# A gated cross-attention block whose context arrives with its features first

### What does this kernel compute?

```python
def attention(q, c):                          # q = layernorm(x), c = ctx_1024, both (32, 256, 512)
    qh, kh, vh = heads(q @ Wq + bq), heads(c @ Wk + bk), heads(c @ Wv + bv)   # 16 heads of 32
    attn = softmax(qh @ kh.T / sqrt(32), axis=-1)
    return merge(attn @ vh) @ Wo + bo

def ffn(x):                                   # x = layernorm of the new x
    probs = softmax(x @ gate_w.T + gate_b, axis=tokens)
    vals, idx = top_k(probs, 8)               # for each batch and expert: 8 tokens
    merged = sum over the 8 of x[idx] * vals  # one row for each batch and expert
    o = [gelu([merged, 1] @ w1), 1] @ w2      # w1 (32, 513, 2048), w2 (32, 2049, 512)
    return zeros.at[idx].add(o * vals)

x = x + tanh(g_xattn) * attention(layernorm(x), ctx_1024)
x = x + tanh(g_ffn) * ffn(layernorm(x))
```

### Which lines change?

The host program stores `ctx_1024` as (batch, 128 features, 4 chunks, 256 tokens), so that a partition's row of a batch is 4 KB long and has its features on partitions. `ct` has this shape now. The transposes of the context, their semaphore and their places in the order of `M` are gone; VectorE casts and subtracts from `ct` itself, in the same slots. The load of the next context waits for the last subtraction (`cT_lo`) instead of the last transpose. The diff is whole:

```diff
--- before.py
+++ after.py
@@ -148,7 +148,7 @@
         biases_at = merged_at + NG * KC * P
         xt = sh.over("xt", merged_at, [P, TT, D])
         xT = sh.over("xT", merged_at + TT * D, [P, 2, KC, T], F32R)
-        ct = sh.over("ct", biases_at, [P, TT, D])
+        ct = sh.over("ct", biases_at, [P, KC, T])
         cT = sh.over("cT", biases_at + TT * D, [P, 2, KC, T], F32R)
 
         v = sh.over("v", biases_at + TT * D + 2 * KC * T, [P, 2, TT, D])
@@ -304,8 +304,8 @@
         n1_sum, n1_mom, n1_guess, n1_step, n1_out = (sem(n) for n in ("n1_sum", "n1_mom", "n1_guess", "n1_step", "n1_out"))
         n2_sum, n2_mom, n2_guess, n2_step, n2_out = (sem(n) for n in ("n2_sum", "n2_mom", "n2_guess", "n2_step", "n2_out"))
 
-        xT_mm, cT_mm, q_mm, k_mm, v_mm, o_mm, x2T_mm = (
-            sem(n) for n in ("xT_mm", "cT_mm", "q_mm", "k_mm", "v_mm", "o_mm", "x2T_mm"))
+        xT_mm, q_mm, k_mm, v_mm, o_mm, x2T_mm = (
+            sem(n) for n in ("xT_mm", "q_mm", "k_mm", "v_mm", "o_mm", "x2T_mm"))
         xT_hi, xT_lo, cT_hi, cT_lo, q_hi, q_lo, k_hi, k_lo = (
             sem(n) for n in ("xT_hi", "xT_lo", "cT_hi", "cT_lo", "q_hi", "q_lo", "k_hi", "k_lo"))
         v_out, x2_sum, x2T_out = (sem(n) for n in ("v_out", "x2_sum", "x2T_out"))
@@ -360,8 +360,8 @@
                     sp.wait_ge(q_mm, 2 * B)
                     pieces_to(0, 1)
                 if has(b, -2, B - 2):
-                    after(sp, cT_mm, 2 * (b + 2))
-                    load(ct, ctx[b + 2], c_in)
+                    after(sp, cT_lo, 2 * (b + 2))
+                    sp.dma_start(ct[:], ctx[b + 2]).then_inc(c_in, 16)
                 if prep:
                     after(sp, score, H * b + 12)
                     fill_stack(2, q_stack, 0, (0, 1, 0, 1), q_in[2])
@@ -577,6 +577,15 @@
                     nc.vector.tensor_scalar(src[:, t, :], src[:, t, :], tile[:, 12 + 2 * t:13 + 2 * t],
                                             tile[:, 30 + t:31 + t], ALU.subtract, ALU.mult).then_inc(s_out, 1)
 
+            def split_ctx(n, i):
+
+                src = ct[:, 2 * i:2 * i + 2, :].rearrange("p a t -> p (a t)")
+                hi = cT[:, 0, 2 * i:2 * i + 2, :].rearrange("p a t -> p (a t)")
+                nc.vector.tensor_copy(hi, src).then_inc(cT_hi, 1)
+                after(dve, cT_hi, 2 * n + i + 1)
+                nc.vector.tensor_tensor(cT[:, 1, 2 * i:2 * i + 2, :].rearrange("p a t -> p (a t)"), src, hi,
+                                        ALU.subtract).then_inc(cT_lo, 1)
+
             def both_halves(n, i, dst, fill, hi, lo):
 
                 after(dve, fill, 2 * n + i + 1)
@@ -650,7 +659,8 @@
 
                     if s in (2, 6) and prep:
                         after(dve, v_mm, 2 * (b + 1))
-                        both_halves(b + 1, (s - 2) // 4, cT, cT_mm, cT_hi, cT_lo)
+                        after(dve, c_in, 16 * (b + 2))
+                        split_ctx(b + 1, (s - 2) // 4)
                     if s == 6 and k == 1 and fin:
                         add_residual(b - 1, q, 0)
                     if s in (10, 12) and ahead:
@@ -794,17 +804,10 @@
                         if end:
                             after(pe, xT_lo, most(2 * (b + 2), 2 * B))
                         spread(b - 1, 1)
-                    if s == 2 and prep:
-                        after(pe, c_in, 16 * (b + 2))
-                        after(pe, o_scale, 2 * b)
-                        if end:
-                            after(pe, xT_lo, most(2 * (b + 2), 2 * B))
-                        turn_tiles(ct, 0, cT_mm)
                     if s == 3 and routing:
-                        after(pe, cT_lo, most(2 * (b + 1) + 1, 2 * B))
+                        after(pe, o_scale, most(2 * b, 2 * B))
                         if end:
                             after(pe, lg_out, b - 1)
-                            after(pe, o_scale, most(2 * b, 2 * B))
                         after(pe, r_dve, N_RDVE * g)
                         for t in range(TT):
                             last = turn(M[:, P * t:P * t + P], picked[:, P * t:P * t + P], ident[:])
@@ -821,21 +824,14 @@
                         for c in range(KC):
                             last = turn(M[:, P * c:P * c + P], merged[:, P * c:P * c + P], ident[:])
                         last.then_inc(r_mt, 1)
-                    if s == 6 and prep:
-                        after(pe, cT_lo, 2 * (b + 1) + 1)
-                        if k == 1:
+                    if s == 9 and attn:
+                        after(pe, o_scale, 2 * b)
+                        if routing:
                             after(pe, r_mtout, g)
-                        turn_tiles(ct, 1, cT_mm)
-                    if s == 9 and attn:
-                        after(pe, cT_lo, most(2 * (b + 2), 2 * B))
-                        if end:
-                            after(pe, o_scale, 2 * b)
                         spread(b, 0)
                     if s == 10 and ahead:
                         after(pe, n1_out, 2 * (b + 3))
                         after(pe, o_scale, 2 * b + 1)
-                        if end:
-                            after(pe, cT_lo, 2 * (b + 2))
                         turn_tiles(xt, 0, xT_mm)
                     if s == 12 and ahead:
                         after(pe, xT_lo, 2 * (b + 2) + 1)
@@ -1097,6 +1093,8 @@
     nc = bacc.Bacc("TRN2", target_bir_lowering=False, num_devices=1)
     arrays, aps = {}, {}
     for name, a in inputs.items():
+        if name == "ctx_1024":
+            a = np.asarray(a).reshape(B, T, KC, P).transpose(0, 3, 2, 1)
         a = np.ascontiguousarray(a)
         arrays[name + "_in"] = a
         aps[name] = nc.dram_tensor(name + "_in", a.shape, mybir.dt.from_np(a.dtype), kind="ExternalInput").ap()
```

### Where does the old version spend its time?

One profiled execution on the slowest core, in us unless ns is written; L12 is line 12 of the kernel. 1 busy time (PEld: TensorE's weight loads), 2 busy tenths in 40 slices (PEclk: granted clock), 3 DMA queues, 4 the chain that ended last, 5 costly groups with the idle time before them and its releaser, 6 DMA issues. The chain is left out here.

```text
span 2235.9 us, 41247 instructions
## 1 busy us (share of the span) xinstructions
PE 1905.9 (85%) x13886; PEld 1354.5 (61%) x13886; DVE 1241.1 (56%) x2533; ACT 972.7 (44%) x3128; POOL 157.9 (7%) x203
## 2 busy tenths in 40 slices
PE   5999999999999999999999999977666666666663
PEld 4788888878888788877888888852212111111132
DVE  5788778877778678777878777751100000000043
ACT  3666666656666665666666666651000000000000
POOL 1001010010011001101001001100000000000000
PEclk7999999999999999999999999997888788787775
DMA  5655655555455645555555656677999999999999
GB/s 158 145 146 150 144 137 143 145 147 141 123 147 152 155 110 147 158 137 148 125 142 154 152 126 148 184 264 314 422 423 422 422 422 422 422 423 422 422 360 386
DMA packets 130315, 520.32 MB, mean 233 GB/s; under 512 B 25677, under 2 KB 25677, under 8 KB 95022
## 3 DMA queue, kind: packets, MB, share of 16 engines
q1 hardware_dynamic: 109318, 460.68, 63.9%
q0 software_dynamic: 12096, 40.38, 5.3%
q10 hardware_dynamic: 8704, 16.78, 2.0%
HBM read 344.99 MB, written 38.40 MB: 171 GB/s over the span
## 5 line engine op out<-in xcount | busy, mean ns | idle before, releaser
L456 ACT ACTIVATE pr<-S,negmax 128x256 f32<-128x256 f32 x1024 | 476.6, 472 | 504.2 <-DVE negmax L632 444.8
L632 DVE TENSOR_REDUCE negmax<-S 128x2 f32<-128x512 f32 x512 | 350.5, 685 | 197.1 <-PE S L764 194.8
L1052 PE MATMUL OP<-ring,hT 128*32 128x512 f32 x1024 | 179.2, 863 | 158.7 <-DMA ring<-L_ffn_w_in 155.6
L774 PE MATMUL TP<-ident,pr 128*128 128x128 f32 x2048 | 307.0, 272 | 0.2
L774 PEld LDWEIGHTS TP<-ident,pr 128*128 128x128 f32 x2048 | 236.1, 140 | 1.7 <-issue 1.7
L725 PE MATMUL A<-xT,w_q 128*128 128x256 f32 x1536 | 216.7, 291 | 7.2 <-issue 5.7
L725 PE MATMUL A<-cT,w_k 128*128 128x256 f32 x1536 | 216.8, 291 | 2.8 <-DVE cT L585 2.8
L764 PE MATMUL S<-k_stack,q_stack 128*128 128x256 f32 x1024 | 210.1, 287 | 9.1 <-ACT pr L456 4.6
L977 ACT ACTIVATE o<-FP 32x512 f32<-32x512 f32 x32 | 18.8, 586 | 455.9 <-PE FP L1059 455.9
L1007 DVE COPY part<-OP 128x512 f32<-128x512 f32 x32 | 22.1, 691 | 346.9 <-PE OP L1055 346.9
L734 PE MATMUL A<-w_o,oT 128*128 128x512 f32 x768 | 209.4, 408 | 0.6 <-DVE oT L623 0.6
(11 more groups left out here) (126 smaller groups left out, 2345.9 us busy)
## 6 DMA issues: line engine op xcount, KB each, us to landing
ring<-L_ffn_w_in SPq DMA_DIRECT2D x256, 1024.0 KB, 26.3
q_stack<-qk SPq DMA_DIRECT2D x512, 128.0 KB, 2.3
k_stack<-qk SPq DMA_DIRECT2D x512, 128.0 KB, 2.4
xt<-x_in SPq DMA_DIRECT2D x32, 512.0 KB, 3.7
ct<-ctx_in SPq DMA_DIRECT2D x32, 512.0 KB, 3.8
x<-x_in POOLq DMA_DIRECT2D x32, 512.0 KB, 4.9
x_scratch<-x POOLq DMA_DIRECT2D x32, 512.0 KB, 3.0
xr<-x_scratch SPq DMA_DIRECT2D x16, 1024.0 KB, 36.1
```

Source lines behind the costliest of these rows:

```text
L456: last = nc.scalar.activation(pr[:, s % 2, q, :], S[s % 2][:, T * q:T * q + T], ACT.Exp, bias=negmax[:, s % 2, q:q + 1], accum_out=den[:, ...
L632: nc.vector.reduce_max(negmax[:, s % 2, :], S[s % 2][:, :].rearrange("p (q t) -> p q t", q=TT), axis=AX.X, negate=True).then_inc(maxed, 1)
L774: last = turn(TP[hh % 2][:, T * kt + P * qt:T * kt + P * qt + P], pr[:, hh % 2, qt, P * kt:P * kt + P], ident[:])
L1052: last = mm(OP[n][B * c:B * c + B, :], hT[:, n, s, B * c:B * c + B], ring[:, PER * n + KC + c, D * s:D * s + D], start=(s == 0), stop=(s = ...
```

### How long did it take before?

| | before |
|---|---|
| median of 3 runs | 2236.57 us (2234.42 to 2243.31) |
| profiled execution, its time | 2237.48 us |
| profiled execution, its span | 2235.9 us |
| PE busy (matmuls) | 1905.9 us, 85% |
| DVE (VectorE) busy | 1241.1 us, 56% |
| ACT (ScalarE) busy | 972.7 us, 44% |
| transfers | 520.32 MB, mean 233 GB/s |
| `ct<-ctx_in` | x32, 512.0 KB each, 3.8 us to landing |

### What happened to the run time?

New time over old: 0.9886, so faster.

The changed kernel takes 2214.01 us (median of 6 runs, 2208.11 to 2222.72) beside 2239.9 us before (median of 6). The ratio is 0.9886, with a 95% interval of 0.986 to 0.9911: faster by 1.1%, or 25.9 us. The profiled execution took 2214.61 us, with a span of 2213.0 us.

The account below looks back on a forecast made before the run. TensorE was taken to bound the attention stage and transfers the expert stage. Two groups of 0.41 us make 0.82 us a batch, 26 us over 32 batches: 2236.6 - 26 = 2210 us, range 2203 to 2221.

Parts of the forecast that it names:

- TensorE sets the time: Attention stage, 600 to 1200 us: TensorE busy 587.34 of 600 us; VectorE counts only where TensorE waits for it.
- a group is worth its start-to-start place, not the 0.66 us shown: TensorE's queue: each group of four context transposes occupies 0.41 us start to start, as it overlaps with what follows.
- 0.82 us in each of 32 batches: Attention stage: two groups of transposes leave TensorE's queue in every batch, 26 us in all.
- waits for the exponentials in the shortened steps: The two shortened steps: part of the 0.82 us may come back as such waits; not in the sum.
- Little change in VectorE's instructions: Context cast (691 ns from PSUM) and subtraction (681 ns when reading SBUF): little change in length expected out of SBUF.
- a relief for VectorE only: The cast's 25.4 us of waiting for the transposes, in 27 times, goes; this helps VectorE only.
- 1.64 us in the start, and perhaps one more: Kernel's start: its contexts' share of the 26 us; beyond the sum, the start may get a us shorter.
- Nothing for the loop: Jumps to the top of TensorE's loop: the prediction held no term for them.
- The later load of the context does no harm: Next context's load starts a few us later, with most of a batch to land; rival: delayed score operands, 2250 us.
- The experts' stage moves forward at its length: Expert stage, bound by transfers (DMA share 0.98): starts the whole 26 us earlier, length unchanged.

### Why was the prediction right, and which steps of it were not?

It said that TensorE sets the time of the attention stage, that eight transposes of the context, 0.41 us for each group of four, leave its queue in each of 32 batches, and that 26 us would follow: 2210 us, within 2203 to 2221. The kernel took 2214.01 us against 2239.9 us before, 25.9 us less. In what follows a plain batch is one whose step holds no routing work, and a stretch runs from one spreading of the softmax denominators to the next, in slots 1 and 9. Sums of stretches come from one profiled execution of each kernel.

- **TensorE sets the time, and a group is worth its start-to-start place, not the 0.66 us shown: held.** This is the main cause. The stretch from slot 1 to slot 9, which held both groups, went from 20.33 to 19.53 us in the plain batches, and the 24 plain stretches together from 483.26 to 464.52 us. One of them, in the last step, never had transposes, so it is 0.81 us for each of 23. With eight useless transposes put back into the queue and nothing else, the sum was 483.11 us again. With TensorE's old waits put back and no transposes, the kernel took 2213.3 us: the waits were worth nothing.
- **0.82 us in each of 32 batches: this step missed.** In the 7 batches with routing the same stretch took 167.10 us in sum, after 166.43 before, where 5.7 us less was forecast. In five of them it grew, from 23.24 to 23.36 us to 23.39 to 24.14 us; in the two others TensorE had waited 1.4 us before the change too. TensorE got there earlier and waited up to 0.79 us for ScalarE's `pickedT`, and up to 0.87 us for VectorE's denominators. So these batches gave back what was forecast for them and 0.7 us more. The prediction allowed for waits for the exponentials in the shortened steps, gave them no size, and did not name these two.
- **Little change in VectorE's instructions, and a relief for VectorE only: missed.** The casts fell from 692 to 418 ns. The subtraction stayed at 693 ns alone and took 1.66 us where GpSimd added the residual bias in SBUF at the same time. The two adds took 3.20 us there instead of 2.52, and VectorE then stood 1.18 us until they ended; together this made the wait of 0.87 us. With GpSimd's adds cut to 8 of 512 columns, which takes away both the collision and the wait for the adds, the subtraction took at most 0.735 us, TensorE's wait was gone, and a stretch with routing took 23.1 instead of 24.1 us. How much of the wait is the long subtraction and how much the late adds no run here separates. ScalarE's 0.79 us stayed.
- **1.64 us in the start, and perhaps one more: near in size, but not by the place of the transposes.** Two of the 32 contexts are prepared ahead of slot 9 of the first batch, so 1.64 us of the 26 were forecast there. This start went from 79.77 to 77.47 us, 2.30 us less. With the useless transposes put back it took 77.61 us, so their place was worth next to nothing there; and in two other kernels with the old transposes it took 78.30 and 78.06 us, so part of the 2.30 us is spread between executions.
- **Nothing for the loop: missed.** The four stretches around the jumps to the top of TensorE's loop got 7.34 us shorter in sum, of which nothing was forecast. Most of it is TensorE's waits there for nothing that the profile shows, which fell from 8.39 to 2.44 us. Such waits hang at least in part on where the code lies, and that the change moved it well is luck: with 24 small transposes of no use in the set-up of the old kernel, which move TensorE's code by 48 places, they fell to 3.25 us, and that kernel took 2232.21 us beside 2236.76 us; in its trace much of the freed time came back as waits for VectorE.
- **The later load of the context does no harm: held.** It landed in 3.8 us as before, and the score operands queued behind it in 2.3 and 2.4 us, as before. TensorE waited for them once, near the start of the kernel, 2.4 us against 1.2 before.
- **The experts' stage moves forward at its length: held.** From TensorE's last spreading of the denominators to the end it took 745.2 us before and 745.9 after.

So the mechanism was right where the transposes were the only thing in the way, and that the sum came out at 25.9 us is partly luck. In the traces the last such spreading came 23.58 us earlier: 18.74 from the plain batches, 2.30 from the start, 7.34 from the loop's tops, less 0.67 in the batches with routing and 4.13 in the other stretches. The last of these is not clear of what single executions differ by: in the kernel with TensorE's old waits put back, which took the same time, these stretches were 3.92 us shorter. The put-back transposes show the same from the other side: they cost 13.9 us and not 25.9 (2227.93 us), since they also filled waits for VectorE (12.5 to 6.1 us in TensorE's list for the normalised x). Where those waits were taken out of both kernels by the short adds, the change was worth 28.9 us (2214.63 to 2185.69 us, medians of two rounds), 5.1 of them in the start and the loop's tops by the traces.

VectorE's relief as such was not measured by itself. The nearest run, each subtraction done twice, put 47.3 us onto VectorE and 12.3 us onto the kernel (2226.27 us), none of it in the plain stretches.

### What carries over to other kernels?

On a full, pipelined TensorE, price what you remove by the distance from its start to the next start, and multiply only by the batches in which no other engine's result is due within that distance; go through each kind of batch, the rare ones too. Moving an operand of VectorE from PSUM to SBUF is not free where GpSimd works in SBUF at that time: look for the overlap before the move, and for short VectorE instructions that are already stretched by it. When two versions of a loop differ by more or less than the work does, compare the instructions behind the jump for waits that nothing in the profile releases.

### What was not expected of the hardware?

- **VectorE from SBUF beside GpSimd.** The 128x512 float32 subtraction with both inputs in SBUF took 0.69 us alone and up to 1.67 us under GpSimd's adds, and the cast from SBUF 0.42 us and up to 1.5 us. With the input in PSUM neither took over 0.693 us in 64 each, where the adds ran at the same time too. GpSimd's adds grew too, from 1.28 to at most 1.73 us (1.53 before the change). The collision was there before the change: the second normalisation's steps on 128x2 elements took 0.15 us alone and up to 1.27 us under the adds, and TensorE waited 11.4 us in sum for the normalised x. The lengths look as if one instruction waited for the other's end: an add that started at 820.70 us and takes 1.28 us alone, and after it 0.69 us, give 822.67 us (an estimate), and the subtraction ended at 822.76. Cutting the adds to 8 columns made the changed kernel 28.3 us faster (2214.01 to 2185.69 us), more than the change itself had brought, and the old one 22.1 us (2236.76 to 2214.63 us); this takes away the collisions and the time of the adds together. The Trainium skill, in GPSIMD Engine Reference, Specifications, says that GpSimd's way into SBUF is shared with VectorE, and that an instruction with two SBUF inputs, or one in a mode that uses two ports, collides with it. The traces agree, with the subtraction for the first kind and the cast for the second.
- **The cast's length hangs on its source.** It took 692 ns from PSUM and 418 ns from SBUF, while the subtraction took 691 and 693 ns. The Trainium skill, in VectorE: DVE Perf Modes, What auto-detection actually checks, names a single source and the destination in SBUF, with outermost dimensions that are even or equal, as the condition of a doubled mode that does not ask for 16-bit data. The trace agrees.
- **A loop's top can stall twice.** In the kernel before, TensorE stood for 0.7 to 1.1 us at the first matmul behind three of the four jumps, and for 1.27 to 1.56 us behind the sixteenth of all four. Moving the code by 48 places took the second stall away. The Trainium skill, in Runtime: NRT & Kernel Launch, Instruction fetch mechanics, says that code comes in blocks of 256 instructions, and that a taken jump to code outside the two blocks at hand has to fetch it first. That the stall went when the code was moved agrees with blocks; their size no run here shows.
